# A new order for TensorE in the first attention stage, with the fold in the score ring and on VectorE

## The diff under test

- In every iteration of the head loop the forward pieces that TensorE makes are shifted by two (5, 6, 7 of one head and 0 to 4 of the next, in place of 3 to 7 and 0 to 2), and the two blocks `weigh(it, 0)` and `weigh(it, 1)`, which stood side by side, as did `score(3)`, `cover(2)` and `score(2)`, are put apart with pieces between them.
- The fold writes a bank of the forward ring in place of the second half of `psO`, with 32 columns of `fold` in place of 9, and VectorE copies it to `folded` in place of ScalarE. It comes at the end of the iteration in place of behind `weigh(it - 1, 2)` in the next.
- `turned` has eight places in place of four.
- VectorE's negation of head n comes behind the first two pieces of head n + 1.

```diff
@@ -165,7 +165,7 @@
         w.mask_t = sb("a0_mask_t", [P, HALVES0, T], F16)
         w.filling = sb("a0_filling", [P, len(FILLED), T])
         w.attn_mask = sb("a0_mask", [P, TT, KW])
-        w.stack64, w.fold = sb("a0_stack64", [P, 64], F16), sb("a0_fold", [P, VW])
+        w.stack64, w.fold = sb("a0_stack64", [P, 64], F16), sb("a0_fold", [P, 32])
         w.bq, w.lows = sb("a0_bq", [P, 1]), sb("a0_lows", [P, 1])
         m.loaded.update(stack=w.stack64[:, :], fold0=w.fold[:, :], bq0=w.bq[:, :], lows=w.lows[:, :])
         m.source.update((n, dram[n]) for n in ("stack", "fold0", "bq0", "lows"))
@@ -497,7 +497,7 @@
 
     a_full, a_read, max_done, b_full = (s.sem(f"a0_{n}") for n in ("a_full", "a_read", "max_done", "b_full"))
     exp_done, pv_done, out_taken = (s.sem(f"a0_{n}") for n in ("exp_done", "pv_done", "out_taken"))
-    fold_full, bias_added = s.sem("a0_fold_full"), s.sem("a0_bias_added")
+    bias_added = s.sem("a0_bias_added")
     cleared, opened = s.sem("a0_cleared"), s.sem("a0_opened")
     filled = {sl: s.sem(f"a0_filled{sl}") for sl in (1, 3)}
     max_stored = [s.sem(f"a0_max_stored{i}") for i in range(2)]
@@ -507,18 +507,26 @@
         def sb(name, shape, dt=F32):
             return stack.enter_context(nc.sbuf_tensor(name, shape, dt))
 
+        TURNED = 8
         mask = w.attn_mask
         probs = sb("a0_probs", [P, 2, SC, T])
-        turned = m.xn[:, 0:8, :].rearrange("p (n a) d -> p n (a d)", a=2)
+        turned = m.xn[:, 0:2 * TURNED, :].rearrange("p (n a) d -> p n (a d)", a=2)
         junk, top = sb("a0_junk", [P, 3, PIECE[0]], F16), sb("a0_top", [P, 2, TT, 4])
         lowest = sb("a0_lowest", [P, 4, TT], F16)
         piece = sb("c1_piece", [P, 3, 2 * P])
         stack64, fold = w.stack64, w.fold
-        psA, psF, psO = m.psT, m.psO[:, T:2 * T], m.psO[:, 0:T]
+        psA, psO = m.psT, m.psO[:, 0:T]
         keys, queries = w.keys, w.queries
 
         def place(n):
             return n // 4 % KEPT0, n % 4
+
+        def piece_number(n, i):
+            folds = [gr for gr in range(GROUPS0) if (4 * gr + 8, 5) <= (n, i)]
+            return 8 * n + i + len(folds)
+
+        def fold_number(gr):
+            return min(8 * (4 * gr + 8) + 5, 8 * HEADS) + gr
 
         def slot_chunks0(sl):
             o, count = 2 * BANK * (sl % 2), len(SLOT_ORDER[sl])
@@ -568,7 +576,7 @@
                         if g >= KEPT0:
                             last = 4 * (g - KEPT0) + 3
                             sp.wait_ge(b_full, 4 * last + 4)
-                            sp.wait_ge(a_full, 8 * last + 8)
+                            sp.wait_ge(a_full, piece_number(last, 7) + 1)
 
                             sp.wait_ge(max_stored[last % 2], 32 * (last // 2 + 1))
                             sp.wait_ge(max_stored[1 - last % 2], 32 * (last // 2 + 1))
@@ -589,7 +597,7 @@
                     if i == 0 and n % 4 == 0:
 
                         pe.wait_ge(w.group_loaded[buf], GROUP_LOADS * (n // 4 // KEPT0 + 1))
-                    p = 8 * n + i
+                    p = piece_number(n, i)
                     if p >= 3:
                         pe.wait_ge(a_read, p - 2)
                     r, o = slice(64 * (j % 2), 64 * (j % 2) + 64), j // 2 * BANK
@@ -649,11 +657,14 @@
 
 
                 def gather(gr):
+                    p = fold_number(gr)
                     pe.wait_ge(out_taken, 4 * gr + 4)
+                    pe.wait_ge(a_read, p - 2)
                     for hh in range(4):
-                        ins = nc.tensor.matmul(psF[32 * hh:32 * hh + VW, :], fold[:, :], turned[:, hh, :],
-                                               start=False, stop=False, skip_group_check=True)
-                    ins.then_inc(fold_full, 1)
+                        ins = nc.tensor.matmul(psA[p % 3][32 * hh:32 * hh + 32, 0:T], fold[:, :],
+                                               turned[:, (4 * gr + hh) % TURNED, :], start=True, stop=True,
+                                               skip_group_check=True)
+                    ins.then_inc(a_full, 1)
 
 
                 def open_banks():
@@ -673,24 +684,26 @@
                     if head:
                         cover(it, 0)
                         score(it, 0)
-                    forwards(it + AHEAD0, [3, 4])
+                    forwards(it + AHEAD0, [5, 6])
                     if 0 <= it - 1 < HEADS:
                         weigh(it - 1, 2)
-                    if it >= 5 and it % 4 == 1:
-                        gather(it // 4 - 1)
-                    forwards(it + AHEAD0, [5])
+                    forwards(it + AHEAD0, [7])
                     if head:
                         score(it, 3)
+                    forwards(it + AHEAD0 + 1, [0])
+                    if head:
                         cover(it, 2)
                         score(it, 2)
-                    forwards(it + AHEAD0, [6, 7])
+                    forwards(it + AHEAD0 + 1, [1, 2])
                     if head:
                         weigh(it, 0)
-                        weigh(it, 1)
-                    forwards(it + AHEAD0 + 1, [0])
                     if 0 <= it + 1 < HEADS:
                         score(it + 1, 1)
-                    forwards(it + AHEAD0 + 1, [1, 2])
+                    forwards(it + AHEAD0 + 1, [3, 4])
+                    if head:
+                        weigh(it, 1)
+                    if it >= 4 and it % 4 == 0:
+                        gather(it // 4 - 1)
 
             @block.scalar
             def _(act):
@@ -713,14 +726,9 @@
 
 
                 def take_out(n):
-                    if n >= 4:
-                        act.wait_ge(fold_full, n // 4)
-                    nc.scalar.copy(turned[:, n % 4, :], psO).then_inc(out_taken, 1)
-
-
-                def take_folded(gr):
-                    act.wait_ge(fold_full, gr + 1)
-                    nc.scalar.copy(w.folded[:, gr, :], psF[:, 0:T])
+                    if n >= TURNED:
+                        act.wait_ge(a_full, fold_number((n - TURNED) // 4) + 1)
+                    nc.scalar.copy(turned[:, n % TURNED, :], psO).then_inc(out_taken, 1)
 
                 fill_first(0)
                 for it in range(HEADS + 2):
@@ -729,8 +737,6 @@
                         exponent(it, 0)
                     if 0 <= it - 1 < HEADS:
                         act.wait_ge(pv_done, it)
-                    if it >= 5 and it % 4 == 1:
-                        take_folded(it // 4 - 1)
                     if 0 <= it - 1 < HEADS:
                         take_out(it - 1)
                     if it < HEADS:
@@ -745,18 +751,25 @@
 
                 def row_max(n, i):
                     t, j = i // 4, i % 4
-                    dve.wait_ge(a_full, 8 * n + i + 1)
-                    nc.vector.tensor_tensor_reduce(junk[:, (8 * n + i) % 3, 0:PIECE[j]], psA[(8 * n + i) % 3][:, 0:PIECE[j]],
+                    p = piece_number(n, i)
+                    dve.wait_ge(a_full, p + 1)
+                    nc.vector.tensor_tensor_reduce(junk[:, p % 3, 0:PIECE[j]], psA[p % 3][:, 0:PIECE[j]],
                                                    mask[:, t, PIECE_AT[j]:PIECE_AT[j] + PIECE[j]], 1.0, LOWEST, ALU.add, ALU.max,
                                                    top[:, n % 2, t, j:j + 1]).then_inc(a_read, 1)
 
 
                 def negative_max(n):
-                    dve.wait_ge(a_read, 8 * n + 8)
+                    dve.wait_ge(a_read, piece_number(n, 7) + 1)
                     if n >= 4:
                         dve.wait_ge(max_stored[n % 2], 32 * (n // 2 - 1))
                     nc.vector.tensor_reduce(lowest[:, n % 4, :], top[:, n % 2, :, :], AX.X, ALU.max,
                                             negate=True).then_inc(max_done, 1)
+
+
+                def take_folded(gr):
+                    p = fold_number(gr)
+                    dve.wait_ge(a_full, p + 1)
+                    nc.vector.tensor_copy(w.folded[:, gr, :], psA[p % 3][:, 0:T]).then_inc(a_read, 1)
 
 
                 def fill_last(n):
@@ -768,12 +781,18 @@
                     if 0 <= it < HEADS:
                         fill_last(it)
                     if 0 <= it + AHEAD0 < HEADS:
-                        for i in range(3, 8):
+                        for i in range(5, 8):
                             row_max(it + AHEAD0, i)
+                    if 0 <= it + AHEAD0 + 1 < HEADS:
+                        for i in range(2):
+                            row_max(it + AHEAD0 + 1, i)
+                    if 0 <= it + AHEAD0 < HEADS:
                         negative_max(it + AHEAD0)
                     if 0 <= it + AHEAD0 + 1 < HEADS:
-                        for i in range(3):
+                        for i in range(2, 5):
                             row_max(it + AHEAD0 + 1, i)
+                    if it >= 4 and it % 4 == 0:
+                        take_folded(it // 4 - 1)
 
             @block.gpsimd
             def _(pool):
@@ -2308,7 +2327,7 @@
         stack=(p[:, None] % 64 == np.arange(64)[None, :]).astype(np.float16),
```

(2 more changed lines are left out.)

## The computation

```python
def _L0_xattn_ref(query, key, value, ..., attn_mask, Wq, bq, Wk, bk, Wv, bv, Wo, bo):   # E = 128, H = 16, D = 8
    q, k, v = (split_heads(y @ W.T + b) for ...)
    scores = jnp.einsum('bhtd,bhsd->bhts', q, k) * scale + attn_mask     # T = 256 queries, S = 1601 keys
    scores = jnp.where(pad, -jnp.inf, scores)
    probs = jax.nn.softmax(scores, axis=-1)
    out = jnp.einsum('bhts,bhsd->bhtd', probs, v)
    return out.transpose(0, 2, 1, 3).reshape(B, T, E) @ Wo.T + bo

x = x + tanh(g_xattn[0]) * _L0_xattn_ref(_layernorm(x), ctx, ctx, ...)    # 8 batches: the stage of the change
x = x + tanh(g_ffn[0]) * _L0_ffn_ref(_layernorm(x), ...)                  # 8 experts, the best tokens over all batches
x = x + tanh(g_xattn[1]) * _L1_xattn_ref(_layernorm(x), ctx, ctx, ...)
x = x + tanh(g_ffn[1]) * _L1_ffn_ref(_layernorm(x), ...)
```

## The kernel as it stood

| what | value |
|---|---|
| median of 3 runs | 1132.11 us (1126.27 to 1134.24) |
| profiled execution | 1120.36 us |
| its span, slowest core | 1118.5 us (cores: 1106.7 to 1118.5) |
| mean granted clock, die 0 and die 1 | 0.924 and 0.924 |
| PE, DVE, ACT, POOL busy in the span | 88%, 81%, 70%, 20% |
| L749 row maximum, 1024 times | 567.0 us |
| L704 exponential, 512 times | 438.6 us |
| L712 and L764 mask fills, 128 times each | 130.1 and 88.3 us |

### Profiler output for the unedited kernel

How to read it: one execution, slowest core, us unless ns; L and a number is a source line. 1 busy time by engine, 2 the same in 40 slices (tenths; PEclk the granted TensorE clock), 3 DMA queues, 4 the chain that set the end, 5 groups by cost and what they waited for, 6 DMA issues and landing times. The chain is left out here.

```text
span 1118.5 us, 28686 instructions; the slowest of 8 cores (1106.7 to 1118.5 us)
## 1 busy us (share of the span) xinstructions
PE 986.7 (88%) x10912; PEld 497.3 (44%) x10912; DVE 905.0 (81%) x3121; ACT 778.2 (70%) x1079; POOL 221.6 (20%) x193
## 2 busy tenths in 40 slices
PE   5667999999999999999999999996363688999967
PEld 3543344444444444444444444436243455556646
DVE  6616999999999999999999999957798677775316
ACT  3423899999999999999999999992250154445432
POOL 2112011111000000000000000001344178788820
PEclk9877899999999999999999999998565599999979
DMA  7793111211111111111111111001700302312010
GB/s 202 210 311 119 26 36 38 52 39 40 30 23 27 22 26 23 23 27 23 26 23 23 27 22 27 13 1 48 260 0 1 74 21 55 68 23 50 2 52 6
DMA packets 81254, 59.31 MB, mean 53 GB/s; under 512 B 44580, under 2 KB 72694, under 8 KB 80733
## 3 DMA queue, kind: packets, MB, share of 16 engines
q1 hardware_dynamic: 81117, 57.48, 19.7%
HBM read 40.74 MB, written 9.09 MB: 45 GB/s over the span
## 5 line engine op out<-in xcount | busy, mean ns | idle before, releaser
L704 ACT ACTIVATE a_probs<-psS 128x1024 f32<-128x1024 f32 (+2 forms) x512 | 438.6, 863 | 30.0 <-PE psS L625 14.3
L749 DVE CUSTOM_DVE_ANT_0 a_junk<-psT,a_mask 128x384 f16<-128x384 f32 (+1 forms) x683 | 372.3, 572 | 12.2 <-PE psT L597 7.4
L625 PE MATMUL psS<-a_queries,a_keys 64*128 64x256 f16 x1664 | 215.2, 275 | 0.7 <-ACT psS L712 0.5
L640 PE MATMUL psX<-a_probs,a_values 128*9 128x256 f32 x3072 | 213.8, 381 | 0.0
L597 PE MATMUL psT<-a_keys,a_queries 64*128 64x384 f16 (+1 forms) x683 | 199.3, 340 | 0.7 <-DVE a_top L749 0.6
L749 DVE CUSTOM_DVE_ANT_0 a_junk<-psX,a_mask 128x384 f16<-128x384 f32 (+1 forms) x341 | 194.7, 571 | 5.1 <-PE psX L597 2.8
L610 PE MATMUL psS<-a_mask_t,a_stack 128*64 128x512 f16 (+1 forms) x1024 | 146.5, 366 | 3.9 <-ACT a_probs L704 0.8
L712 ACT COPY psS<-a_filling 128x1024 f32<-128x1024 f32 x128 | 130.1, 1017 | 9.2 <-PE psS L661 5.1
L597 PE MATMUL psX<-a_keys,a_queries 64*128 64x384 f16 (+1 forms) x341 | 115.8, 340 | 0.3 <-DVE a_top L749 0.2
L625 PEld LDWEIGHTS psS<-a_queries,a_keys 64*128 64x128 f16 x1664 | 65.6, 94 | 101.7 <-issue 94.6
L1179 POOL MEMSET r_ones<- 128x128 f16 x1 | 0.2, 204 | 492.4 <-POOLq L818 492.4
(11 more groups left out here) (392 smaller groups left out, 1361.3 us busy)
## 6 DMA issues: line engine op xcount, KB each, us to landing
a_kd<-p_kst SPq DMA_DIRECT2D x16, 416.0 KB, 9.1
p_ctxT<-in_ctx_t SPq DMA_DIRECT2D x6, 832.0 KB, 12.0
a_keys<-a_kd SPq DMA_DIRECT2D x96, 51.0 KB
a_both<-a_made_first SPq DMA_DIRECT2D x32, 132.0 KB, 2.4
a_queries<-a_lowest SPq DMA_DIRECT2D x256, 0.5 KB, 2.1
a_queries<-a_qd SPq DMA_DIRECT2D x64, 52.0 KB
a_both<-a_made_last SPq DMA_DIRECT2D x32, 100.1 KB, 2.3
a_keys<-a_kd SPq DMA_DIRECT2D x96, 24.0 KB
```

The source lines that it names most:

```text
L625: ins = nc.tensor.matmul(m.psS[:, o:o + T], keys[r, 4 * buf + hh, key_cols(cs[x])], queries[r, buf, hh, :], start=False, stop=True, skip_g ...
L640: ins = nc.tensor.matmul(psO[o:o + VW, :], w.values[:, b, PROB_ORDER[at], h, :], probs[:, n % 2, at, :], start=(sl == 0), stop=False, skip ...
L704: nc.scalar.activation(dst, slot_chunks0(sl), ACT.Exp).then_inc(exp_done, 1)
L749: nc.vector.tensor_tensor_reduce(junk[:, (8 * n + i) % 3, 0:PIECE[j]], psA[(8 * n + i) % 3][:, 0:PIECE[j]], mask[:, t, PIECE_AT[j]:PIECE_A ...
```

## Measured

Run time went up by 1.4%.

| | before | after |
|---|---|---|
| median | 1130.51 us (4 runs, 1126.27 to 1134.24) | 1146.64 us (4 runs, 1145.23 to 1147.54) |
| ratio, 95% interval | | 1.0143 (1.0102 to 1.0183) |
| first to last fill by VectorE (128 heads), cores at full clock | 633.6 to 636.0 us | 652.1 to 653.2 us (four cores) |
| us per head, between 300 and 700 us | 4.99 | 5.12 |

The kernel became 16 us slower. In some executions, of the kernel before as well, the cores of one die run a few per cent longer at a lower clock, and every ratio here leaves those out. A head's time is counted from VectorE's instructions: 18 a head before (1443 in 400 us, 4.99 us a head), 18.25 after, as every fourth head has the fold copy (1425, 5.12 us). 128 times 0.13 us is 17 us, so the whole loss lies in the head loop.

What follows compares the result with a forecast made beforehand. The prediction took VectorE, 96.8% busy in the head loop, as the limit. Adding 11 us for the fold copy and removing 16 us of idle time gave -5 us, so 1127 us, range 1115 to 1137 us.

Steps and rivals of the forecast that it cites:

- with the blocks spread ... I expect about three quarters of the idle to go: Head loop, first attention stage: spreading TensorE's blocks removes 15 to 16 us of VectorE's 21 us idle time.
- VectorE is the engine with the least to spare: Head loop: VectorE is 96.8% busy between 400 and 500 us, working 4.82 of 4.99 us per head; ScalarE 94.5%.
- it has some slack: Head loop: TensorE's 99.6% includes pipeline latency, and its loads wait for ScalarE and, 72 times in 96 heads, VectorE.
- the negation's wait: VectorE's idle time before the negation, 3.4 us in 96 heads, expected to shrink with the negation behind two pieces.
- The copy on VectorE: Fold copy moved from ScalarE to VectorE: 256 columns, estimated 345 ns each, times 32 groups 11 us more.
- The way to the other side: VectorE's waits only move, as the ring also carries the fold: full 11 us stay, about 1143 us; over 1% slower, chance 0.11.

## Afterwards

### Why the prediction was wrong

The prediction said 1127 us (1115 to 1137) and, as likeliest, no change: VectorE is the limit at 4.82 us of work in 4.99 us a head, TensorE has slack, spreading TensorE's blocks would take away three quarters of VectorE's idle time (16 us), the copy given to VectorE would cost 11 us. The kernel took 1146.64 us, 16 us more than before, ratio 1.0143.

**The step that failed** is "with the blocks spread ... I expect about three quarters of the idle to go". VectorE's idle time doubled instead: 6.2% of 5.12 us is 0.32 us a head, against 0.16 before. The main cause is TensorE's new order. It places `weigh(it, 1)` behind the score of slot 1 of the next head and ahead of cover 0 and score 0. The score of slot 1 must wait for ScalarE's mask fill, and ScalarE's next exponential of slot 0 waits for score 0, so what lies between sits in a loop through both engines: 5.02 us a head, where a head without a fold took 4.91. ScalarE's wait for scores rose from 0.3 us to 59.2 us in 480 us. Three runs show it: the new order alone, put into the kernel before, took 1148.64 us (ratio 1.0219), more than the whole change, and the same 5.02 us in a head without a fold; the changed kernel with the old order took 1139.66 and 4.98; and with both weighing blocks in that stretch, at the same work, the changed kernel took 1198.52 us and 5.45 in such a head.

The Trainium skill, PSUM — Partial Sum Buffer, section "Engine vs sequencer instructions", says that matmuls start and complete in program order. The trace of the changed kernel agrees: the weighing had its input from 401.20 us on and ran at 405.20, behind a score that was held until 404.70 by ScalarE's fill.

**"VectorE is the engine with the least to spare"**: right as a share, wrong as a limit. Before the change, too, a head without a fold was set by a loop. The kernel before, core 5, in order of time:

```profile
405.04 0.63 DVE L749 CUSTOM_DVE_ANT_0 a_junk<-psX,a_mask 128x449 f16<-128x449 f32 x1
...
407.62 0.63 DVE L749 CUSTOM_DVE_ANT_0 a_junk<-psT,a_mask 128x449 f16<-128x449 f32 x1
...
408.31 0.33 PE L597 MATMUL psT<-a_keys,a_queries 64*128 64x384 f16 x1
...
408.57 1.05 PE L640 MATMUL psX<-a_probs,a_values 128*9 128x256 f32 x16
...
409.55 0.09 PEld L597 LDWEIGHTS psT<-a_keys,a_queries 64*128 64x128 f16 x1 [0.43 <-DVE a_top L749]
409.55 0.36 PE L597 MATMUL psT<-a_keys,a_queries 64*128 64x449 f16 x1
...
409.95 0.63 DVE L749 CUSTOM_DVE_ANT_0 a_junk<-psT,a_mask 128x449 f16<-128x449 f32 x1
```

VectorE works from row maximum 0 (405.04) to row maximum 4 (407.62), whose end frees the bank of piece 7 (408.31); then TensorE has both weighing blocks (408.57) and piece 0 of the next head (409.55), for which VectorE waits until 409.95: 4.91 us. With the old order and the negation behind two later pieces this loop took 0.07 us more, 4.98, and with the negation back directly behind its eighth piece 4.91 again. The 3% of idle time were not spare time to be had by reordering, but the part of the loop in which VectorE has its turn off.

**"it has some slack"**, said of TensorE because its loads wait for VectorE 72 times in 96 heads, was a misread row. All 72 are the load of piece 0 behind the two weighing blocks, as at 409.55 above, 0.43 us each. VectorE's read that this load needs, row maximum 5, had run from 408.16 to 408.72 us; what it waited for was TensorE's own blocks, and those are a part of the loop.

**That the negation's wait goes when it comes behind two later pieces**: it went, 3.4 us to 0.0, and cost time under the old order: ratio 1.0116 with the later negation and 1.004 with the early one, 0.07 us in each head or 9 us in all. Ahead of piece 0 the negation was done while VectorE waited for TensorE anyway; behind pieces 0 and 1 its 0.07 us lie in the loop. What it does under the new order alone was not tried.

**The copy on VectorE, an estimated 345 ns or 11 us in all**: it took 420 ns, 13 us for 32. What the fold in the ring and on VectorE costs with the order and the negation as before is less, 5 us (1133.8 us, ratio 1.004), since a head with a fold rises by less than the copy, from 5.24 to 5.41 us. The effects don't add: order alone 2.2%, the rest alone 1.2%, together 1.4%. Under the new order a head with a fold takes 5.71 us with the fold as before and 5.45 in the changed kernel. ScalarE's fold copy and its wait stood in the loop and left it; that this gives the time back is read from the order of the rows, as the negation differs between the two as well.

**The way to the other side** was seen as VectorE keeping the full 11 us, 1143 us: close in size and wrong in cause. The range stopped at 1137 because no term of the sum priced TensorE's order for ScalarE, which was taken to be off the path, as it would work 4.6 us of 4.99. A block of 0.55 us between a wait for it and a wait by it was enough to use that up.

Not settled: which order would bring a gain. With `weigh(it, 1)` directly behind `weigh(it, 0)` the ratio was 1.0156, and with it in the next iteration 1.017. The first lay 10 us and the second about 20 us above its forecast range, because each place closes another loop, of 5.04 and 5.05 us.

### What to carry to other kernels

Here three engines were each over 90% busy and handed work to each other, and the time of a round was that of the longest closed loop of waits, not of the busiest engine. Before moving a block, write down for each place the block that was waited for just ahead of it and the engine that waits just behind it, and add up each closed round; a block is free only where it lies in no round that is near the longest. A small instruction that runs while its engine waits anyway is best left there: taking its own wait away may put it on the path.

### What the runs showed of the hardware

The negation, a reduction of 8 columns on VectorE, has a row of 0.16 us, yet behind a row maximum that doesn't feed it the next instruction starts 0.07 us after it (404.36 to 404.43 in the kernel after). The Trainium skill, Perfetto Trace Analysis, section "Optimizing Scalar/DVE Operations", says that the overhead of an instruction, about 60 ns for VectorE on SBUF, is time in which it keeps the engine busy, and that the profiled latency is about twice this, as the acknowledgement of the write overlaps with the next instruction. The 0.07 us against a row of 0.16 agrees with that.

On cores 0, 1, 6 and 7 of the kernel after, the granted clock stood at 0.81 from 130 to 190 us or longer (on core 7 to 230) with TensorE about 99% busy, and then rose to 1.00 while the head loop went on, with TensorE 94% busy; on the other four it was 1.00. Core 7 between 190 and 210 us:

```profile
190.00:210.00 20.00, 19.78 (x229) 6.43 (x229) 17.89 (x63) 15.91 (x21) 3.07 (x5) 0.81 0.12 25
```

VectorE ran 63 to 68 instructions in 20 us there, and 71 to 73 at full clock, and these four cores took 657.7 to 663.7 us from the first to the last head's mask fill, the others 652.1 to 653.2. The change doesn't decide it: the run with the order and the negation of before, which took 1133.8 us, had 0.81 on all eight cores between 130 and 190 us, and the one with the new order alone on none. It is a reason to take the cost of the change from stretches at full clock. The Trainium skill, TensorE: Matmul & The Clock Gate, section "Seeing it yourself", tells of a peak-current limit that takes a whole die to 13/16 of the clock and holds it while the load lasts. The 0.81 agrees with 13/16; but here it came on two cores of each die while the other two had 1.00, and it ended while the loop went on. Whether it is that limit, no run here shows.
